# A tower of four blocks: the third block's recurrence with its forget gate in PSUM, and fewer unread products in three norms

## The chip, the cores and the metric

The kernel runs on one core of a Trainium2 chip. The metric is the time of one execution in device microseconds; a kernel's time is the median of its runs. Before the change three runs gave 730.91, 731.91 and 733.72 us, so the median is 731.91.

The core has five engines that work side by side and meet at semaphores: TensorE (PE, with its weight loads PEld), VectorE (DVE), ScalarE (ACT), GpSimd (POOL) and SyncE (SP, which here issues transfers). TensorE writes to PSUM, in banks of 512 numbers in each of 128 partitions. The other tensors of the kernel lie in SBUF, most of them in one large tile, `arena`, so many rows of the trace read `arena<-arena`.

## The reference

An image is cut into 16 sequences of 36 tokens, 576 tokens of 256 features. Four blocks follow, each with a sequence layer and an expert layer:

```python
h = h + _L1_attn_ref(_layernorm(h, axis=-1), ...)
h = h + _L1_ffn_ref(_layernorm(h, axis=-1), ...)
h = h + _L2_attn_ref(_layernorm(h, axis=-1), ...)   # the change's recurrence is in here
h = h + _L2_ffn_ref(_layernorm(h, axis=-1), ...)
```

The sequence layer of the third block (L2) is a recurrence with gates on 512 inner features:

```python
f_gate = einsum(ag, w_f); i_gate = einsum(ag, w_i); hidden = einsum(ag, w_h)
diff = softplus(-f_gate) - softplus(-i_gate)
log_f = -softplus(diff)
log_i = -softplus(-diff)
log_tilde_h = log_g(hidden)           # log(h + 0.5) for h >= 0, else log(sigmoid(h))
a_star = cumsum(log_f, axis=1)
log_h0_b = cumlogsumexp(log_i + log_tilde_h - a_star, axis=1)
h_t = exp(a_star + log_h0_b)
h = (h_t[:, -1:, :] + skip * act) * silu(z)
out = einsum('bse,de->bsd', h, w_down) + b_down
```

Outside the logarithms this is h_t = f h_(t-1) + i g, with f = sigmoid(-diff), i = 1 - f and g = max(hidden + 0.5, sigmoid(hidden)); only the last h_t of each sequence is read.

## The kernel before

All 576 tokens stay in SBUF. Each layer begins with a norm, in the same way: VectorE takes the statistics of five token tiles (`variances`, L1773), ScalarE their inverse root, VectorE writes the normalised tiles one by one (`norm_to_xh`, L1799), TensorE transposes each (`transpose_x`, L621) and ScalarE copies the result from PSUM into `XT` (`xt_copy`, L1295 or, scaled, L1300). The first product of the layer reads `XT`. While VectorE works at the norm, TensorE runs products that nobody reads (`warm`, 128x512 in bf16): `keep_warm(turns, bank, root)` runs four in each turn of a loop, then waits for the variances if `root` is given, and runs two more. Which engine is waited for in a norm so hangs on the number of turns. In the first block's expert layer (`ffn0`) the norm's products go to a router; the layer's rows are then sent to their experts, and weights are loaded per block of rows, both issued behind the router.

In the third block's recurrence the 512 features lie in four chunks (m = 0 to 3) of 128 partitions and 576 tokens. `df` holds hidden, `xm` the logarithm's difference and later h_t, `fi` the gates i (index 1) and f (index 0), `zz` silu(z), `ac` the activation. For each chunk:

- ScalarE takes three sigmoids: of hidden, into PSUM (`SP_`, L1612), and of -xm and xm, into `fi` (L1615).
- VectorE forms max(hidden + 0.5, sigmoid) (L2462), multiplies by the gate i (L2466), sets f to zero at the first token of each sequence (L2470), so that the 16 sequences run in one scan, and scans (L2472).
- GpSimd multiplies `zz` by the last h_t of each sequence (L1731), for chunks 0 to 2; VectorE does this for chunk 3 (L2475).
- TensorE multiplies the result with `w_down` (ten products of 128x256 a chunk), after the products of the skip path, in the order of the chunks.

The semaphores: `sig` counts ScalarE's sigmoids, `g_max` VectorE's maxima (and its last product), `gates_read` the scans, `h2_ready` GpSimd's products. VectorE, ScalarE and GpSimd run their lists in the order in which the code is written. TensorE's part waits for GpSimd three times and for VectorE at last:

```python
for k in range(KI):
    if k < KI - 1:
        pe.wait_ge(sem("h2_ready"), k + 1)
    else:
        pe.wait_ge(sem("g_max"), KI + 1)
    for j in range(NT):
        last = mm(TM(j), df[:, k, tsl(j)], wdn_s[:, k, :], False, k == KI - 1)
```

Of the kernel before, what the change touches and what calls it, by code (L numbers as in the profile page):

```python
# [20 lines left out]
ALU = mybir.AluOpType  # L21
ACT = mybir.ActivationFunctionType
# [3 lines left out]
T = NB * L  # L26
# [7 lines left out]
TH = T // 2  # L34
# [9 lines left out]
KI = INNER // 128  # L44
# [108 lines left out]
def tower(nc, patches, w_tok, w_rnn, w_moe0, b2_moe0, w_in, w_x, w_dt, w_out, w_l1, be2_l1, w_up, w_gates, w_down,  # L153
# [3 lines left out]
    with ctx:  # L157
        def sb(name, shape, dt=F32):
            return ctx.enter_context(nc.sbuf_tensor(name, shape, dt))
# [3 lines left out]
        def sem(name):  # L163
            if name not in sems:
                sems[name] = ctx.enter_context(nc.semaphore(name))
            return sems[name]


        PS = ctx.enter_context(nc.psum_tensor("PS", [128, 8, 512], F32))
# [49 lines left out]
        root_mul, root_add, root = ([sb(f"{x}{n}", [TT, NT, n]) for n in (4, 5, 6)] for x in ("root_mul", "root_add", "root"))  # L219
# [32 lines left out]
        def part(at, *shape):  # L252
            n = int(np.prod(shape))
            assert at + n <= ARENA, (at + n, ARENA)
            names = "abcd"[:len(shape)]
            if len(shape) == 1:
                return arena[:, at:at + n]
            return arena[:, at:at + n].rearrange(f"p ({' '.join(names)}) -> p {' '.join(names)}",
                                                 **dict(zip(names, shape)))
# [77 lines left out]
        xm = part(0, KI, T)  # L337
# [8 lines left out]
        df = part(o2 + U2, KI, T)  # L346
        fi = part(o2 + 2 * U2, KI, 2, T)
# [5 lines left out]
            at = 4 * ((m + 1) % 2) + 2 * g  # L353
            return PS[:, at:at + 2, 0:TH]

        def SP_(m):
            return PS[:, 2 * (m % 2):2 * (m % 2) + 2, 0:TH]

        x_small = [wrnn_s[0:HB, :, :, :].rearrange("p a k d -> p (a k d)")[:, 0:ALIKE * XW].rearrange("p (u d) -> p u d", d=XW),
                   TMP[0:HB, :, :].rearrange("p j d -> p (j d)")[:, 0:(NT - 1) * XW].rearrange("p (u d) -> p u d", d=XW)]  # L360
# [65 lines left out]
        def by_seq(x):  # L426
            return x.rearrange("p (b l) -> p b l", l=L)
# [168 lines left out]
        def _(pe):  # L596
# [3 lines left out]
            def idle_products(n, bank=7, width=512):  # L600

                for _ in range(n):
                    mm(PS[:, bank, 0:width], warm[:, 0:128], warm[:, 0:width])

            def keep_warm(turns, bank=7, root=None):

                with pe.Fori(0, turns):
                    idle_products(4, bank)
                if root:
                    pe.wait_ge(sem("var_ready"), root)  # L610
                    idle_products(2, bank)
# [335 lines left out]
            def combined_weights():  # L947

                pe.wait_ge(sem("ld_l1a"), 64)
                for m in range(KD):  # L950
                    for k in range(KD):
                        last = nc.tensor.transpose(PS[:, 0, D * m + 128 * k:D * m + 128 * (k + 1)],
                                                   win_s[:, k, 128 * m:128 * (m + 1)], ident[:, :])
                last.then_inc(sem("wc_psum"), 1)
                pe.wait_ge(sem("wc_copied"), 1)
                for q in range(KD):
                    for m in range(KD):
                        last = mm(PS[:, 1, D * q:D * (q + 1)], wx_s[:, m, 128 * q:128 * (q + 1)], winT[:, m, :], m == 0, m == KD - 1)
                last.then_inc(sem("wc_psum"), 1)
                for k in range(KD):  # L960
                    for m in range(KD):
                        last = mm(PS[:, 2, 2 * NS * k:2 * NS * (k + 1)], winT[:, m, 128 * k:128 * (k + 1)],
                                  wx_s[:, m, D:D + 2 * NS], m == 0, m == KD - 1)
                last.then_inc(sem("wc_psum"), 1)
                pe.wait_ge(sem("wc_copied"), 2)
                for k in range(KD):
                    for q in range(KD):
                        last = mm(PS[:, 3, D * k:D * (k + 1)], wx_s[:, q, 128 * k:128 * (k + 1)], wdt_s[:, q, :], q == 0, q == KD - 1)
                last.then_inc(sem("wc_psum"), 1)

            combined_weights()
            keep_warm(6, root=3)
            pe.wait_ge(sem("wc_copied"), 4)
            transpose_x("ffn0")
            pe.wait_ge(sem("dve_set"), 1)
# [180 lines left out]
            last_sums()  # L1156


            keep_warm(3, 5, root=15)
            transpose_x("attn2")  # L1160
            pe.wait_ge(sem("ld_l2a"), 48)
            pe.wait_ge(sem("xt_ready"), 3 * SUB["attn2"] + 3)
# [65 lines left out]
            routed("ffn2")  # L1228


            keep_warm(3, 3, root=17)
            transpose_x("attn3")
            pe.wait_ge(sem("ld_lru"), 32)
            pe.wait_ge(sem("xt_ready"), 3 * SUB["attn3"] + 3)
# [30 lines left out]
        def _(act):  # L1265
# [294 lines left out]
            def two(x):  # L1560
                return x.rearrange("p (h t) -> p h t", h=2)
# [45 lines left out]
            act.wait_ge(sem("gates_read"), KI)  # L1607
            for m in range(KI):
                act.wait_ge(sem("hidden_act" if m < 2 else "hidden_dve"), m % 2 + 1)
                if m >= 2:  # L1610
                    act.wait_ge(sem("g_max"), m - 1)
                nc.scalar.activation(SP_(m), two(df[:, m, :]), ACT.Sigmoid).then_inc(sem("sig"), 1)  # L1612
                act.wait_ge(sem("diff_ready"), m + 1)
                for g, sign in ((1, -1.0), (0, 1.0)):
                    nc.scalar.activation(fi[:, m, g], xm[:, m, :], ACT.Sigmoid, scale=sign).then_inc(sem("sig"), 1)  # L1615

            xt_copy("ffn2")
            gate_exp("ffn2")
# [12 lines left out]
        def _(pool):  # L1631
# [9 lines left out]
            g = nc.gpsimd  # L1641
# [86 lines left out]
                ln_diff(m)  # L1728
            for m in range(KI - 1):
                pool.wait_ge(sem("gates_read"), KI + m + 1)  # L1730
                nc.gpsimd.tensor_tensor(by_seq(df[:, m, :]), by_seq(zz[:, m, :]),  # L1731
                                        by_seq(xm[:, m, :])[:, :, L - 1:L].to_broadcast([128, NB, L]), ALU.mult)\
                    .then_inc(sem("h2_ready"), 1)
# [7 lines left out]
        def _(dve):  # L1741
            v = nc.vector
            chain = [0]

            def link(ins):

                chain[0] += 1
                ins.then_inc(sem("dve_step"), 1)
                dve.wait_ge(sem("dve_step"), chain[0])

            def mark(ins):

                chain[0] += 1
                ins.then_inc(sem("dve_step"), 1)

            def join():
                dve.wait_ge(sem("dve_step"), chain[0])
# [677 lines left out]
            def two(x):  # L2435
                return x.rearrange("p (h t) -> p h t", h=2)
# [22 lines left out]
            for m in range(KI):  # L2459

                dve.wait_ge(sem("sig"), 3 * m + 1)
                v.scalar_tensor_tensor(two(df[:, m, :]), two(df[:, m, :]), 0.5, SP_(m), ALU.add, ALU.max)\  # L2462
                    .then_inc(sem("g_max"), 1)
                dve.wait_ge(sem("g_max"), m + 1)
                dve.wait_ge(sem("sig"), 3 * m + 2)
                mark(v.tensor_tensor(df[:, m, :], df[:, m, :], fi[:, m, 1], ALU.mult))  # L2466
                if m == 0:
                    gate_diff(KI - 1)
                dve.wait_ge(sem("sig"), 3 * m + 3)
                mark(v.memset(by_seq(fi[:, m, 0])[:, :, 0:1], 0.0))  # L2470
                join()
                v.tensor_tensor_scan(xm[:, m, :], fi[:, m, 0], df[:, m, :], 0.0, ALU.mult, ALU.add)\  # L2472
                    .then_inc(sem("gates_read"), 1)
            dve.wait_ge(sem("gates_read"), 2 * KI)
            v.tensor_tensor(by_seq(df[:, KI - 1, :]), by_seq(zz[:, KI - 1, :]),  # L2475
# [213 lines left out]
```

## Time and profile before

| | us |
|---|---|
| median of three runs | 731.91 (730.91 to 733.72) |
| the profiled execution | 733.01 |
| its span in the trace | 731.2 |
| TensorE busy | 674.4 (92% of the span) |
| VectorE busy | 345.1 (47%) |
| ScalarE busy | 257.5 (35%) |
| GpSimd busy | 141.0 (19%) |

The span is the stretch from the first instruction to the last in one profiled execution; that execution took 1.8 us more than its span. Busy shares are averages over many stages. TensorE's 92% holds its unread products, so it does not say that TensorE is the limit everywhere; which engine is waited for has to be read stage by stage, from the engines' timelines.

### The profile page before, as it was taken

The page shows a single profiled execution, that of the slowest core. Times are in us where ns is not written, and L with a number is a line of the kernel's source. Part 1 is how long each engine was busy: PE and PEld are TensorE (multiplying, and loading weights), DVE is VectorE, ACT ScalarE, POOL GpSimd, SP SyncE. Part 2 cuts the span into 40 slices and gives each one's busy share as a digit, 9 for nine tenths or more (in the row PEclk, how much of TensorE's full clock was granted, in tenths as well). Part 3 has the DMA queues.
Part 4 walks back from the last instruction along what each step waited for, and adds up shares of the span by engine and source line. Part 5 has one row for each costly group of instructions (what it writes and reads, how often), then busy time and mean ns, then how long its engine had stood idle before and what let it go on. Part 6 is the DMA issues. An engine that isn't in the chain of part 4 may idle for free.

```text
span 731.2 us, 15951 instructions
## 1 busy us (share of the span) xinstructions
PE 674.4 (92%) x6465; PEld 519.9 (71%) x6465; DVE 345.1 (47%) x1033; ACT 257.5 (35%) x643; POOL 141.0 (19%) x114
## 2 busy tenths in 40 slices
PE   8998899899866698998989999999999999999997
PEld 6666588786523356875755678888986567998996
DVE  3427560005899987568668641211117762211114
ACT  0533344553633335573792222222210212222221
POOL 2000010004099700130061221111100040111110
PEclk9999999999999999999999999999999999999999
DMA  8990089935545330000003889999347047999923
GB/s 307 396 324 18 8 311 367 384 120 190 183 125 146 100 131 1 0 1 1 0 1 116 312 291 345 378 364 368 141 141 305 1 169 250 353 377 356 356 88 104
DMA packets 30196, 144.97 MB, mean 198 GB/s; under 512 B 4592, under 2 KB 14640, under 8 KB 23600
## 3 DMA queue, kind: packets, MB, share of 16 engines
q1 hardware_dynamic: 26352, 136.31, 51.3%
q0 software_dynamic: 2624, 6.71, 2.6%
q10 hardware_dynamic: 1152, 0.98, 0.4%
q8 instruction: 49, 0.80, 0.4%
q14 instruction: 19, 0.16, 0.1%
HBM read 133.19 MB, written 10.79 MB: 197 GB/s over the span
## 4 chain that ended last, share of the span: by engine, by line
PE 69%; DVE 10%; DMA 6%; ACT 5%; issue 5%; POOL 2%; SPq 1%; DVEq 0%; ACTq 0%; POOLq 0%
PE PS L598 66%; DVE arena L2290 4%; DMA y_slots<-arena 2%; PE PS L657 2%; DMA x_slots<-XHW,posu 1%; DMA arena<-bc_scratch 1%; DMA gatew<-gate_w 1%; SPq L442 1%; PE PS L621 1%; DMA arena<-x_slots 1%; POOL arena L1697 1%; ACT XT L1295 1%; POOL x_slots L1662 1%; DVE arena L2466 0%; PE PS L1086 0%
## 5 line engine op out<-in xcount | busy, mean ns | idle before, releaser
L598 PE MATMUL PS<-arena 128*64 128x64 f32 (+4 forms) x3090 | 249.0, 265 | 10.8 <-issue 2.5
L598 PEld LDWEIGHTS PS<-arena 128*64 128x64 f32 (+1 forms) x3090 | 210.6, 154 | 39.2 <-issue 14.9
L2053 DVE TENSOR_TENSOR arena<-arena,PS 128x384 f32<-128x384 f32 (+1 forms) x66 | 26.9, 407 | 174.0 <-ACT arena L1339 174.0
L1339 ACT ACTIVATE arena<-PS 128x384 f32<-128x384 f32 (+1 forms) x66 | 27.2, 413 | 132.8 <-PE PS L598 132.8
L598 PE MATMUL PS<-warm 128*128 128x512 bf16 (+2 forms) x309 | 70.2, 353 | 1.8 <-POOL warm L1632 1.3
L1675 POOL DMA_INDIRECT y_tok<-arena,yto x32 | 29.7, 927 | 194.2 <-ACT arena L1356 90.5
L598 PE MATMUL PS<-arena,ident 128*128 128x512 f32 (+1 forms) x128 | 39.9, 461 | 18.6 <-POOL arena L1697 18.6
L1697 POOL TENSOR_TENSOR arena<-arena 128x1152 f32<-128x1152 f32 (+1 forms) x15 | 50.3, 3356 | 23.4 <-DVE arena L2290 20.0
L1662 POOL DMA_INDIRECT x_slots<-XHW,posu x25 | 24.1, 966 | 154.0 <-DVE posu L1967 147.3
L598 PE MATMUL PS<-arena,wsh 128*64 128x64 f32 (+3 forms) x680 | 50.5, 250 | 2.9 <-ACT arena L1331 2.3
L598 PEld LDWEIGHTS PS<-arena,wsh 128*64 128x64 f32 (+1 forms) x680 | 45.5, 159 | 6.3 <-issue 3.3
L598 PEld LDWEIGHTS PS<-warm 128*128 128x128 bf16 (+1 forms) x309 | 27.3, 101 | 29.6 <-issue 6.0
L598 PEld LDWEIGHTS PS<-arena,ident 128*128 128x128 f32 x128 | 18.9, 198 | 39.3 <-POOL arena L1697 30.3
L2290 DVE TENSOR_TENSOR_SCAN arena<-PS,arena 128x576 f32<-128x576 f32 x30 | 39.0, 1341 | 0.0
L2074 DVE SCALAR_TENSOR_TENSOR H<-arena,wgt,H 128x256 f32<-128x256 f32 (+1 forms) x15 | 7.2, 481 | 64.2 <-DMA arena<-y_slots,posu 63.6
L1492 ACT ACTIVATE PS<-arena 128x560 f32<-128x560 f32 x32 | 23.3, 731 | 35.5 <-DVE arena L2290 35.5
L1274 ACT ACTIVATE root_mul<-mv,root_eps 128x15 f32<-128x15 f32 x18 | 5.6, 310 | 78.4 <-DVE mv L1773 78.4
L1766 DVE BATCH_NORM_STATS2 stats<-PS 128x6 f32<-128x256 f32 (+1 forms) x55 | 21.1, 421 | 24.9 <-PE PS L598 24.3
L598 PE MATMUL PS<-wsh,arena 128*64 128x128 f32 (+1 forms) x208 | 28.7, 319 | 0.0
L598 PEld LDWEIGHTS PS<-arena,wrnn_s 128*64 128x64 f32 x560 | 19.3, 137 | 9.6 <-ACT arena L1432 8.8
L598 PE MATMUL PS<-arena,wrnn_s 128*64 128x64 f32 x560 | 24.2, 228 | 2.0 <-ACT arena L1432 0.4
L598 PE MATMUL PS<-XT,wx 128*128 128x384 f32 (+1 forms) x96 | 25.3, 409 | 0.5 <-ACT arena L1356 0.5
(328 smaller groups left out, 952.3 us busy)
## 6 DMA issues: line engine op xcount, KB each, us to landing
arena<-w_moe SPq DMA_DIRECT2D x24, 2176.0 KB, 9.7
arena<-w_moe SPq DMA_DIRECT2D x9, 2052.0 KB, 14.6
wsh<-w_moe SPq DMA_DIRECT2D x8, 2176.0 KB, 10.3
arena<-bc_scratch SPq DMA_DIRECT2D x32, 288.0 KB, 3.8
wsh<-w_moe SPq DMA_DIRECT2D x3, 2052.0 KB, 13.2
wx<-w_moe SPq DMA_DIRECT2D x1, 2176.0 KB, 19.1
wx<-w_sh SPq DMA_DIRECT2D x1, 2176.0 KB, 10.6
arena<-x_slots SPq DMA_DIRECT2D x2, 1032.0 KB, 5.2
```

The lines of the kernel that those rows point to most:

```text
L442: sp.dma_start(dst, src).then_inc(sem("ld_" + name), 16)
L598: return nc.tensor.matmul(out_, l, r, start=start, stop=stop, skip_group_check=True)
L621: last = nc.tensor.transpose(PS[:, j // 2, at:at + n_], XH[0:n_, j, 128 * d:128 * (d + 1)], ident[0:n_, 0:n_])
L657: last = nc.tensor.transpose(PS[:, 7 - p, SB * d:SB * d + n_], rows_of(name, b)[:, 128 * d:128 * (d + 1)], ident[0:n_, 0:n_])
L1339: nc.scalar.activation(firsts(sg_s[x][:, 0:3 * SB], n_), firsts(PS[:, 2 * x, 0:3 * SB], n_), ACT.Silu)\
L1492: nc.scalar.activation(inner(dA[d]), inner(dl[:, d, :]), ACT.Exp, scale=A_s[:, d, bass.ds(n, 1)])\
L1662: pool.indirect_dma_start(x_slots, bass.IndirectOffsetOnAxis(ap=posu[0:TILE_N[j], k, j:j + 1], axis=0), tile(XHW, j), None).then_inc(sem(" ...
L1675: pool.indirect_dma_start(y_tok, bass.IndirectOffsetOnAxis(ap=yto[0:n_, u:u + 1], axis=0), y_s[p][0:n_, :], None).then_inc(sem(f"back{p}") ...
L1697: nc.gpsimd.tensor_tensor(hC[:, n % 2, d, :], hs_[:, n % 2, d, :], bcC[:, n:n + 1, :].to_broadcast([128, half - 2, T]), ALU.mult)\
L1766: mark(v.bn_stats(tile(stats, j), src))
L2053: ins = v.tensor_tensor(firsts(hid_b[x][:, 0:full], n_), firsts(sg_s[x][:, 0:full], n_), firsts(PS[:, 2 * x + 1, 0:full], n_), ALU.mult)
L2290: v.tensor_tensor_scan(hs_[:, n % 2, d], dA[d], dBx[:, n % 2, d], 0.0, ALU.mult, ALU.add)\
```

## The change

Two things are edited. In three norms `keep_warm` runs fewer turns: that of the first expert layer (`ffn0`, `root=3`) 3 and not 6, that of the third block's sequence layer (`attn2`, `root=15`) 2 and not 3, and that of the fourth block's sequence layer (`attn3`, `root=17`) 2 and not 3. In the recurrence, the sigmoid of hidden goes into `fi[:, m, 0]` in SBUF, and the forget gate f into PSUM, in one of two places by turns (`F_`). `g_max` now counts VectorE's products with the gate i. GpSimd's product for chunk m waits, besides the scan of chunk m, for VectorE's product of chunk m + 1.

```diff
-        def SP_(m):
-            return PS[:, 2 * (m % 2):2 * (m % 2) + 2, 0:TH]
+        def F_(m):
+            return PS[:, 2 * (m % 2):2 * (m % 2) + 2, :].rearrange("p b c -> p (b c)")[:, 0:T]
...
-            keep_warm(6, root=3)
+            keep_warm(3, root=3)
...
-            keep_warm(3, 5, root=15)
+            keep_warm(2, 5, root=15)
...
-            keep_warm(3, 3, root=17)
+            keep_warm(2, 3, root=17)
...
                 act.wait_ge(sem("hidden_act" if m < 2 else "hidden_dve"), m % 2 + 1)
+                act.wait_ge(sem("diff_ready"), m + 1)
+                nc.scalar.activation(fi[:, m, 0], df[:, m, :], ACT.Sigmoid).then_inc(sem("sig"), 1)
+                nc.scalar.activation(fi[:, m, 1], xm[:, m, :], ACT.Sigmoid, scale=-1.0).then_inc(sem("sig"), 1)
                 if m >= 2:
-                    act.wait_ge(sem("g_max"), m - 1)
-                nc.scalar.activation(SP_(m), two(df[:, m, :]), ACT.Sigmoid).then_inc(sem("sig"), 1)
-                act.wait_ge(sem("diff_ready"), m + 1)
-                for g, sign in ((1, -1.0), (0, 1.0)):
-                    nc.scalar.activation(fi[:, m, g], xm[:, m, :], ACT.Sigmoid, scale=sign).then_inc(sem("sig"), 1)
+                    act.wait_ge(sem("gates_read"), KI + m - 1)
+                nc.scalar.activation(F_(m), xm[:, m, :], ACT.Sigmoid).then_inc(sem("sig"), 1)
...
                 pool.wait_ge(sem("gates_read"), KI + m + 1)
+                pool.wait_ge(sem("g_max"), m + 2)
...
                 dve.wait_ge(sem("sig"), 3 * m + 1)
-                v.scalar_tensor_tensor(two(df[:, m, :]), two(df[:, m, :]), 0.5, SP_(m), ALU.add, ALU.max)\
-                    .then_inc(sem("g_max"), 1)
-                dve.wait_ge(sem("g_max"), m + 1)
+                link(v.scalar_tensor_tensor(df[:, m, :], df[:, m, :], 0.5, fi[:, m, 0], ALU.add, ALU.max))
                 dve.wait_ge(sem("sig"), 3 * m + 2)
-                mark(v.tensor_tensor(df[:, m, :], df[:, m, :], fi[:, m, 1], ALU.mult))
+                v.tensor_tensor(df[:, m, :], df[:, m, :], fi[:, m, 1], ALU.mult).then_inc(sem("g_max"), 1)
                 if m == 0:
                     gate_diff(KI - 1)
                 dve.wait_ge(sem("sig"), 3 * m + 3)
-                mark(v.memset(by_seq(fi[:, m, 0])[:, :, 0:1], 0.0))
+                mark(v.memset(by_seq(F_(m))[:, :, 0:1], 0.0))
                 join()
-                v.tensor_tensor_scan(xm[:, m, :], fi[:, m, 0], df[:, m, :], 0.0, ALU.mult, ALU.add)\
+                dve.wait_ge(sem("g_max"), m + 1)
+                v.tensor_tensor_scan(xm[:, m, :], F_(m), df[:, m, :], 0.0, ALU.mult, ALU.add)\
                     .then_inc(sem("gates_read"), 1)
```

VectorE's list at chunks 0 and 1 of the recurrence stood so before (the scan is printed under its instruction's form, SCALAR_TENSOR_TENSOR; L2451 is the difference of the gates for chunk 3):

```order
L2462 SCALAR_TENSOR_TENSOR arena<-arena,PS 128x576 [waits sig]
L2466 TENSOR_TENSOR arena<-arena 128x576 [waits sig,g_max]
L2451 TENSOR_TENSOR arena<-arena 128x576 [waits gates_read,ln_diff]
L2470 MEMSET arena 128x16 [waits sig]
L2472 SCALAR_TENSOR_TENSOR arena<-arena 128x576 [waits dve_step]
L2462 SCALAR_TENSOR_TENSOR arena<-arena,PS 128x576 [waits sig]
L2466 TENSOR_TENSOR arena<-arena 128x576 [waits sig,g_max]
L2470 MEMSET arena 128x16 [waits sig]
L2472 SCALAR_TENSOR_TENSOR arena<-arena 128x576 [waits dve_step]
```

and stands so after the change:

```order
L2463 SCALAR_TENSOR_TENSOR arena<-arena 128x576 [waits sig]
L2465 TENSOR_TENSOR arena<-arena 128x576 [waits sig,dve_step]
L2452 TENSOR_TENSOR arena<-arena 128x576 [waits gates_read,ln_diff]
L2469 MEMSET PS 128x16 [waits sig]
L2472 SCALAR_TENSOR_TENSOR arena<-PS,arena 128x576 [waits g_max,dve_step]
L2463 SCALAR_TENSOR_TENSOR arena<-arena 128x576 [waits sig]
L2465 TENSOR_TENSOR arena<-arena 128x576 [waits sig,dve_step]
L2469 MEMSET PS 128x16 [waits sig]
L2472 SCALAR_TENSOR_TENSOR arena<-PS,arena 128x576 [waits g_max,dve_step]
```

No instruction has changed its place; the PSUM operand has moved from the maximum to the memset and the scan.

On GpSimd, at the end of the recurrence's part of its list (L1722 and L1717 are earlier products of the same layer, L1662 sends rows for the expert layer behind it), one wait is added:

```order
 L1722 TENSOR_TENSOR arena<-arena 128x576 [waits z_read,gates_psum]
 L1717 TENSOR_TENSOR arena<-arena 128x576 [waits g_ln]
-L1731 TENSOR_TENSOR arena<-arena 128x576 [waits gates_read] x3
+L1732 TENSOR_TENSOR arena<-arena 128x576 [waits g_max,gates_read] x3
 L1662 DMA x_slots<-XHW,posu 1664x258 [waits pos_ready]
 L1662 DMA x_slots<-XHW,posu 1664x258 x9
```

The three products stand where they stood, each behind two waits in place of one. TensorE's list has the same rows as before, since the turns of a loop are a number in it; SyncE's is the same.

## Rows read from the trace of the kernel before

**Rows 1.** Page, the chain that ended last, shares of the span by engine.
```profile
PE 69%; DVE 10%; DMA 6%; ACT 5%; issue 5%; POOL 2%; SPq 1%; DVEq 0%; ACTq 0%; POOLq 0%
```
**Rows 2.** Timeline of VectorE in the recurrence: start, duration, line, tiles, [idle before <-releaser].
```profile
379.43 0.76 DVE L2466 TENSOR_TENSOR arena<-arena 128x576 f32<-128x576 f32 x1 [0.27 <-DVE arena L2462]
...
382.20 0.73 DVE L2462 SCALAR_TENSOR_TENSOR arena<-arena,PS 128x576 f32<-128x576 f32 x1
382.96 1.20 DVE L2466 TENSOR_TENSOR arena<-arena 128x576 f32<-128x576 f32 x1
384.12 0.07 DVE L2470 MEMSET arena<- 128x16 f32 x1
...
385.50 0.73 DVE L2462 SCALAR_TENSOR_TENSOR arena<-arena,PS 128x576 f32<-128x576 f32 x1
...
392.22 0.76 DVE L2475 TENSOR_TENSOR arena<-arena 128x576 f32<-128x576 f32 x1
```
**Rows 3.** Timeline of GpSimd in the recurrence, the first of three alike.
```profile
382.36 1.18 POOL L1731 TENSOR_TENSOR arena<-arena 128x576 f32<-128x576 f32 x1 [4.48 <-DVE arena L2472]
```
**Rows 4.** Timeline of TensorE at the end of the recurrence.
```profile
383.92 2.47 PE L598 MATMUL PS<-arena 128*128 128x256 f32 x10
...
390.20 2.57 PE L598 MATMUL PS<-arena 128*128 128x256 f32 x10 [0.73 <-POOL arena L1731]
393.04 2.57 PE L598 MATMUL PS<-arena 128*128 128x256 f32 x10 [0.27 <-DVE arena L2475]
395.54 4.06 PE L598 MATMUL PS<-warm 128*128 128x512 bf16 x18
```
**Rows 5.** VectorE and GpSimd in other layers: two timelines, and a group by line.
```profile
248.53 2.60 DVE L2290 TENSOR_TENSOR_SCAN arena<-PS,arena 128x576 f32<-128x576 f32 x2
...
248.69 2.61 POOL L1697 TENSOR_TENSOR arena<-arena 128x1152 f32<-128x1152 f32 x1 [1.58 <-DVE arena L2282]
...
L2257 DVE SCALAR_TENSOR_TENSOR arena<-arena 128x576 f32<-128x576 f32 x2 | 1.5, 759 | 0.1
```
**Rows 6.** Timelines of three engines in the first changed norm.
```profile
69.20 5.78 PE L598 MATMUL PS<-warm 128*128 128x512 bf16 x26
...
72.89 1.70 DVE L1799 TENSOR_SCALAR XHW<-H,mv,root 128x256 f32<-128x256 f32 x5
...
75.56 1.98 ACT L1300 ACTIVATE XT<-PS,colv 128x256 f32<-128x256 f32 x6 [2.94 <-PE PS L621]
...
77.68 2.44 PE L598 MATMUL PS<-gatew,XT 128*128 128x96 f32 x20 [0.91 <-ACT XT L1300]
```
**Rows 7.** Timelines in the norm before the second block's sequence layer, not changed.
```profile
178.38 1.70 DVE L1799 TENSOR_SCALAR XHW<-H,mv,root 128x256 f32<-128x256 f32 x5
...
179.66 1.42 ACT L1295 ACTIVATE XT<-PS 128x512 f32<-128x512 f32 x3 [1.54 <-PE PS L621]
```
**Rows 8.** Timelines in the norm before the third block's sequence layer.
```profile
337.61 2.34 DVE L1799 TENSOR_SCALAR XHW<-PS,mv,root 128x256 f32<-128x256 f32 x5
...
341.21 2.18 PE L598 MATMUL PS<-XT,arena 128*128 128x288 f32 x8 [0.31 <-ACT XT L1295]
```
**Rows 9.** Timelines in the norm before the fourth block's sequence layer.
```profile
553.00 2.35 DVE L1799 TENSOR_SCALAR XHW<-PS,mv,root 128x256 f32<-128x256 f32 x5
...
556.73 1.45 PE L598 MATMUL PS<-XT,wlru_s 128*128 128x288 f32 x5 [0.36 <-ACT XT L1295]
```
**Rows 10.** Timelines in the second block's second norm, unchanged: one turn, six products.
```profile
274.39 2.34 DVE L1799 TENSOR_SCALAR XHW<-PS,mv,root 128x256 f32<-128x256 f32 x5
...
277.64 0.57 PE L598 MATMUL PS<-gatew,XT 128*128 128x96 f32 x3 [0.27 <-ACT XT L1295]
```
**Rows 11.** Windows: stretch, length, busy by engine, PEclk, DMA share, GB/s.
```profile
69.00:75.00 6.00, 6.00 (x30) 2.84 (x29) 5.28 (x20) 0.90 (x2) 0.00 (x0) 1.00 0.01 1
246.00:251.00 5.00, 2.43 (x8) 1.13 (x8) 4.90 (x4) 2.20 (x3) 3.42 (x2) 1.00 0.38 105
251.80:252.40 0.60, 0.60 (x2) 0.14 (x1) 0.60 (x1) 0.19 (x1) 0.00 (x0) 0.50 0.00 0
```

## The prediction

> **What bounds the kernel now.** I read the page's chain first: TensorE's share says that its program, not the transfers, carries most of the end [rows 1]. But the change touches no product that is read; it touches four places, and in each of them I read the timeline engine by engine, to see who is waited for. In the third block's recurrence the chain is on VectorE: per chunk it runs a maximum, a product, a small memset and a scan without a gap, and one step takes 385.50 - 382.20 = 3.30 us [rows 2]. GpSimd, idle until each scan ends, then makes the skip gate's product of 1.18 us [rows 3], and TensorE takes each up for 2.50 us (393.04 to 395.54) [rows 4]. The last product of TensorE waits for VectorE's own last one, which ends at 392.22 + 0.76 = 392.98, so the handover takes 0.06 us; the third had ended at about 390.20 + 2.50 = 392.70, so TensorE had only 0.34 us to spare there. That small number decides this part. In the three norms the reader is to compare the start of the normalised tiles (L1799) with the start of the first product that reads XT: 4.79 us in the first changed norm, 3.60 and 3.73 in the others [rows 6, 8, 9], against 3.25 in a norm whose program holds less idle work [rows 10].
>
> **First norm, six turns to three.** TensorE runs 26 unread products in 5.78 us, 0.22 each, and they end at about 75.0, though VectorE begins the tiles at 72.89 [rows 6]. With 14 they are over by 69.2 + 14 x 0.22 = 72.3, or 72.8 with the last two held for the variance; the tiles are now what the transposes wait for. The norm before the second block shows that case: ScalarE's first copy of XT starts 179.66 - 178.38 = 1.28 us after the tiles begin [rows 7]. So here it starts at 72.89 + 1.28 = 74.17 and not at 75.56: -1.39 us. The six scaled copies (1.98 us) last as long as before, and the router's products, which follow them, move as much. Whether it reaches the end: the weight loads and row transfers of this expert layer are issued behind its router, and the transfer engines are idle at 0.01 before it [rows 11], so no transfer stands at a fixed time for the gain to run into. I take all of it; the bounds are 0 (the weight stream swallows it) and 1.39.
>
> **The other two norms, three turns to two.** Four products fewer, 0.88 us. Both read their tiles from PSUM, as does the reference norm [rows 10]: 337.61 + 3.25 = 340.86 in place of 341.21, -0.35. In the last the same step gives 553.00 + 3.25 = 556.25 in place of 556.73, -0.48; its first product also waits for a load of weights, so I take the smaller 0.35 for it too. Behind the first stands a stretch of TensorE products, behind the second VectorE's recurrence, which waits for the first two sums, so both arrive whole. Bounds: 0 and these numbers, for the tiles take their time whatever the idle products do.
>
> **The recurrence, on VectorE.** The maximum of h (now L2463) takes its sigmoid from SBUF instead of PSUM; an instruction of that kind with SBUF operands alone takes 0.759 us [rows 5] against 0.73, and to the next start it was already 0.76 (382.20 to 382.96) [rows 2]. ScalarE's three sigmoids only change order and place, and run chunks ahead; f of chunk 2 now waits for the scan of chunk 0, which ends near 382.3, long before it is read at about 386.6. The scan reads f from PSUM: two such scans take 2.60 us [rows 5], 1.30 each, against 385.50 - 384.12 = 1.38 for memset and scan together now, so at most 0.05 a step, which I leave out. The term that counts is the product (L2466, now L2465): 1.20 us in chunk 1 [rows 2], while GpSimd's product, begun at 382.36, is still running until 383.54 [rows 3]. VectorE's last product, of the same shape and with GpSimd idle, takes 0.76 [rows 2]. GpSimd is now held until the next chunk's product is done, so I give the product 0.76: 0.44 a step in chunks 1, 2 and 3, together 1.32 us off VectorE's chain. That it stays at 1.20 is the other bound.
>
> What GpSimd then does to the scan, the rows show too: with its product of twice the size beginning 0.16 us after a scan from PSUM, the scans take 1.30 each and the product 2.61, of which half is 1.31 [rows 5]. So neither holds the other much. The Trainium skill (SBUF — State Buffer, Who interferes with whom) states that GpSimd and VectorE share a pair of SBUF ports, that an instruction of VectorE with two SBUF inputs contends for it while one with at most one SBUF input does not, and that whoever comes first has it to its end. The product and the PSUM scan agree with it, at 1.20 and 1.30 us; by it the new maximum, with two SBUF inputs, could be held as well, for which no run here has a row; it would not be, and the sum would stand, as long as GpSimd ends 1.18 + 0.06 us after a product and the maximum begins 1.38 after it.
>
> **The recurrence, on GpSimd and TensorE.** This is the wait that the change adds, and I follow it to the end. Chunk 1 begins at 382.20 as before. A step is now 3.30 - 0.44 = 2.86 us, so chunk 3 begins at 382.20 + 5.72 = 387.92, its product ends 0.76 + 0.76 later at 389.44. Only then may GpSimd begin the product of chunk 2: the handover of 0.06 and 1.18 us make 390.68. TensorE begins its third product at 390.74, where it was 390.20, ends it at 393.24, and only then comes to the fourth. VectorE's last product is ready at 392.98 - 1.32 = 391.66 and waits 1.6 us for TensorE. So the fourth begins at 393.24 in place of 393.04: +0.20 us. What was saved on VectorE is given back by the queue behind GpSimd: two products of TensorE, 5.0 us, now stand behind the third product of GpSimd, and that comes later than before. The bounds: -0.07, if the 0.27 us that VectorE waits ahead of chunk 0's product [rows 2] go away, for they lie ahead of all of this; +0.33, if GpSimd's product takes the 1.31 us of [rows 5]; and +1.5, if VectorE's products stay at 1.20 (389.44 becomes 390.76). I take 0.20, since its durations are those of the same instructions.
>
> **Sum.** -1.39 - 0.35 - 0.35 + 0.20 = -1.89 us. The profiled execution lasted 733.01 (span 731.2 and 1.8 around it) and would last 731.1. It lies 1.1 above the median of the three runs, 731.91, so I forecast a median of 730.0, 0.26% less. The three runs themselves span 2.8 us, and 0.5% of the time, 3.7 us, is about what a measurement of this kernel can tell from no change.
>
> **Rivals.**
> 1. The expert layer swallows the first norm's gain: its rows and weights arrive when they did. For it speaks that the layer streams an expert's weights for nearly every block, which could set its pace; against it that these loads are issued behind the router, into idle transfer engines [rows 11]. Then -0.50: 731.4.
> 2. VectorE's saving does come through, because TensorE's last products are not held by GpSimd: then the fourth begins at 391.7, -1.35, and the sum is -3.44: 728.5. For it the chain in the trace, where VectorE comes last; against it the 0.34 us to spare [rows 4].
> 3. The other side: GpSimd and the scan do exclude each other at this place. GpSimd starts 0.06 after the product, the scan, with the memset of 0.07 ahead of it, hardly sooner, so the scan can lose: it then waits for nearly all of 1.18 us, say 1.15, in each of chunks 1 and 2, and the third product of GpSimd is 2.3 us later. Then +2.5 in the recurrence and +0.4 in all: 732.3, slower than before. It decides from 1.05 us a scan on, half of the 2.09 that the norms give. Against it the scans from PSUM under a running GpSimd [rows 5].
> 4. TensorE's clock. After a stretch of 5 us in which TensorE was busy for 2.43, it ran at 0.50 of full speed, its lower level of 1.2 GHz [rows 11]. The change leaves TensorE idle for some 0.5 us ahead of the first norm's tiles and 1.1 us behind the recurrence's unread products, where 0.00 and 0.00 were. If the clock falls in the first router, its products (2.44 us [rows 6]) take twice as long: +2.44 - 1.89 = +0.55, 732.5; if it also falls for the recurrence's last two products, 5.0 us, 737.5, over 0.5% slower. Against it: TensorE waits 0.73 and 0.91 us at [rows 4, 6] and the products behind run at their usual pace.
>
> **How the numbers follow.** The forecast has 0.64, and its own range is 729.0 to 731.3: from the 0.20 that I took, the recurrence's bounds lie 0.27 below and, up to half of the last one, 0.6 above, and I allow 0.7 us for the transfers and the scatter. Rival 1 has 0.13, rival 2 0.09, rival 3 0.08, rival 4 0.06. The range takes in rivals 1 and 3 and the centre of rival 2: 728.4 to 732.5. Faster by over 0.5% is below 728.25: half of rival 2 and the forecast's tail, 0.08. Slower by over 0.5% is above 735.6: half of rival 4, 0.03. The rest, 0.89, is within 0.5%.
>
> **What would show it.** Right: the first copy of XT about 1.3 us behind the first tile in the first norm, the distance from the first tile to the product at 3.3 in the others; VectorE's products (L2465) at 0.76 in all chunks; GpSimd's third product beginning only behind chunk 3's product; TensorE's third and fourth products back to back, with no wait for VectorE between them. Wrong: the fourth product beginning before the third chunk's has run, a maximum (L2463) or scan well over its time, a granted clock under 1 around the routers, or the rows of the first expert layer landing no earlier, counted from the start.

## Result and profile after

The changed kernel took 731.17 us (median of 16 runs, 729.06 to 732.44), the kernel before 732.84 beside it (16 runs, 730.91 to 737.23). The ratio of the two sets of runs is 0.9969, with a 95% interval of 0.9954 to 0.9984: about 2.3 us less, and within 0.5% of before. (It is not the quotient of the two medians, which is 0.9977, 1.67 us less.) Two later comparisons of the same two kernels gave 0.9984 (0.9964 to 1.0005) and 0.9968 (0.9941 to 0.9996). Weighted by one over the square of their intervals, the three make 0.9973 with 0.0011 to either side, 2.0 us less with 0.8 to either side. The forecast was 1.89 us less, and a median of 730.0.

Some lines of the program have new numbers: the maximum is L2463 (L2462 before), the product with the gate i L2465 (L2466), GpSimd's product L1732 (L1731), the normalised tiles L1800 (L1799).

The page of the profiled execution (732.04 us, span 730.2), busy time by engine and the chain that ended last:

```profile
PE 669.4 (92%) x6414; PEld 518.0 (71%) x6445; DVE 343.7 (47%) x1033; ACT 258.5 (35%) x643; POOL 141.2 (19%) x114
...
PE 66%; DVE 13%; DMA 6%; issue 6%; ACT 5%; POOL 1%; SPq 1%; DVEq 0%; ACTq 0%; POOLq 0%
```

TensorE is busy for 5.0 us less, about the 20 unread products of 0.22 us that were taken out (4.4), but that says nothing of the time. In the chain 3% of the span, 22 us, have moved from TensorE to VectorE (against [rows 1]), more than the edits can move. The page does not show this change; the stages do.

The timelines of the three norms after the change (start, duration, engine, line, tiles, idle before and its releaser), to be laid beside [rows 6, 8, 9]:

```profile
68.10 2.54 PE L598 MATMUL PS<-warm 128*128 128x512 bf16 x9
71.02 0.60 PE L598 MATMUL PS<-warm 128*128 128x512 bf16 x2 [0.38 <-DVE mv L1774]
71.58 1.70 DVE L1800 TENSOR_SCALAR XHW<-H,mv,root 128x256 f32<-128x256 f32 x5
72.91 1.99 ACT L1300 ACTIVATE XT<-PS,colv 128x256 f32<-128x256 f32 x6 [1.60 <-PE PS L621]
75.04 2.44 PE L598 MATMUL PS<-gatew,XT 128*128 128x96 f32 x20 [0.92 <-ACT XT L1300]
...
336.51 2.34 DVE L1800 TENSOR_SCALAR XHW<-PS,mv,root 128x256 f32<-128x256 f32 x5
339.81 3.39 PE L598 MATMUL PS<-XT,arena 128*128 128x288 f32 x13 [0.32 <-ACT XT L1295]
...
552.41 2.34 DVE L1800 TENSOR_SCALAR XHW<-PS,mv,root 128x256 f32<-128x256 f32 x5
555.76 2.42 PE L598 MATMUL PS<-XT,wlru_s 128*128 128x288 f32 x9 [0.36 <-ACT XT L1295]
```

In the first norm the unread products are now over about when the tiles begin (71.62 and 71.58; TensorE waits 0.38 us for the variances ahead of its last ones), and the first copy of XT follows 1.33 us behind, not 2.67. From the tiles to the first product that is read it is 3.46 us (4.79 before), 3.30 (3.60) and 3.35 (3.73): -1.33, -0.30 and -0.38.

The timelines of the recurrence, VectorE from the maximum of chunk 1 on, then GpSimd, then TensorE, to be laid beside [rows 2 to 4]:

```profile
380.87 0.73 DVE L2463 SCALAR_TENSOR_TENSOR arena<-arena 128x576 f32<-128x576 f32 x1
381.64 0.76 DVE L2465 TENSOR_TENSOR arena<-arena 128x576 f32<-128x576 f32 x1
382.40 0.07 DVE L2469 MEMSET PS<- 128x16 f32 x1
382.51 1.36 DVE L2472 TENSOR_TENSOR_SCAN arena<-PS,arena 128x576 f32<-128x576 f32 x1
383.78 0.73 DVE L2463 SCALAR_TENSOR_TENSOR arena<-arena 128x576 f32<-128x576 f32 x1
...
387.46 0.76 DVE L2465 TENSOR_TENSOR arena<-arena 128x576 f32<-128x576 f32 x1
...
389.72 0.76 DVE L2475 TENSOR_TENSOR arena<-arena 128x576 f32<-128x576 f32 x1
...
382.54 1.18 POOL L1732 TENSOR_TENSOR arena<-arena 128x576 f32<-128x576 f32 x1 [6.04 <-DVE arena L2465]
385.45 1.18 POOL L1732 TENSOR_TENSOR arena<-arena 128x576 f32<-128x576 f32 x1 [1.73 <-DVE arena L2465]
388.36 1.18 POOL L1732 TENSOR_TENSOR arena<-arena 128x576 f32<-128x576 f32 x1 [1.73 <-DVE arena L2465]
...
383.77 2.57 PE L598 MATMUL PS<-arena 128*128 128x256 f32 x10 [1.07 <-POOL arena L1732]
386.69 2.57 PE L598 MATMUL PS<-arena 128*128 128x256 f32 x10 [0.35 <-POOL arena L1732]
389.60 5.07 PE L598 MATMUL PS<-arena 128*128 128x256 f32 x20 [0.34 <-POOL arena L1732]
394.60 4.06 PE L598 MATMUL PS<-warm 128*128 128x512 bf16 x18
```

VectorE's products take 0.76 us each, and its last one is done at 390.48, 9.61 behind the start of chunk 1's maximum (before: 392.98 - 382.20 = 10.78). Yet TensorE's products are over 394.60 - 380.87 = 13.73 us behind that start, where it was 395.54 - 382.20 = 13.34. The third and fourth product stand in one row of 20, with no wait between them: what VectorE saved is not waited for by anyone. A narrow margin keeps it saved: GpSimd's first product ends at 382.54 + 1.18 = 383.72, and the next maximum, which now has two SBUF inputs, begins 0.06 us later, at 383.78, where the prediction had 0.14 us between them.

Two windows of the changed kernel, the first router and the recurrence's end (busy time by engine, granted clock, transfer share, GB/s):

```profile
72.00:80.00 8.00, 6.27 (x44) 4.63 (x45) 3.40 (x24) 3.51 (x8) 0.00 (x0) 1.00 0.01 3
380.00:396.00 16.00, 14.03 (x57) 8.10 (x58) 12.88 (x20) 4.76 (x7) 3.54 (x3) 1.00 0.08 16
```

The granted clock is 1.00 in both, in spite of the idle 0.38 us in the norm and the 1.07 us ahead of the recurrence's products.

### The profile page after: what moved, and what is told of

Same layout as the page of the kernel before. It is cut to its first block, busy times and chain, and to the rows that moved or that the text cites. A ratio compares the mean times of both kernels' runs of the same rounds, so it can differ in the third digit from the quotient of the medians.

```text
span 730.2 us, 15878 instructions
## 1 busy us (share of the span) xinstructions
PE 669.4 (92%) x6414; PEld 518.0 (71%) x6445; DVE 343.7 (47%) x1033; ACT 258.5 (35%) x643; POOL 141.2 (19%) x114
## 4 chain that ended last, share of the span: by engine, by line
PE 66%; DVE 13%; DMA 6%; issue 6%; ACT 5%; POOL 1%; SPq 1%; DVEq 0%; ACTq 0%; POOLq 0%
PE PS L598 63%; DVE arena L2291 5%; DMA y_slots<-arena 2%; PE PS L657 2%; DMA x_slots<-XHW,posu 1%; PE PS L621 1%; DVE stats L1767 1%; SPq L442 1%; DMA gatew<-gate_w 1%; DMA arena<-x_slots 1%; DMA arena<-bc_scratch 1%; ACT XT L1295 1%; POOL x_slots L1662 1%; PE PS L1086 0%; ACT arena L1601 0%
## 5 line engine op out<-in xcount | busy, mean ns | idle before, releaser
L598 PE MATMUL PS<-warm 128*128 128x512 bf16 (+2 forms) x258 | 62.0, 347 | 4.7 <-POOL warm L1632 1.3
L598 PE MATMUL PS<-arena,ident 128*128 128x512 f32 (+1 forms) x128 | 38.4, 445 | 20.2 <-POOL arena L1697 20.2
L1662 POOL DMA_INDIRECT x_slots<-XHW,posu x25 | 24.2, 968 | 151.7 <-DVE posu L1968 145.0
L598 PEld LDWEIGHTS PS<-warm 128*128 128x128 bf16 (+1 forms) x289 | 25.2, 101 | 27.9 <-issue 6.0
```

The costliest lines, as they stand in the source:

```text
L598: return nc.tensor.matmul(out_, l, r, start=start, stop=stop, skip_group_check=True)
L1662: pool.indirect_dma_start(x_slots, bass.IndirectOffsetOnAxis(ap=posu[0:TILE_N[j], k, j:j + 1], axis=0), tile(XHW, j), None).then_inc(sem(" ...
```

## Experiments

Edits are shown against the changed kernel. "Recurrence" is the time from the start of chunk 1's maximum to the end of TensorE's last product there, "stage" that from the third block's first product on XT to the normalised tiles of its expert layer.

| run | ratio to before | 95% interval | recurrence | stage |
|---|---|---|---|---|
| before | 1 | | 13.34 | 57.69 |
| after | 0.9969 | 0.9954 to 0.9984 | 13.73 | 58.15 |
| e1_recurrence | 0.9985 | 0.9958 to 1.0012 | 13.73 | 58.14 |
| e2_norms | 0.9972 | 0.9945 to 0.9999 | 13.34 | 57.70 |
| e3_first12 | 1.0070 | 1.0047 to 1.0093 | 13.74 | 58.13 |
| e4_third_free | 0.9948 | 0.9925 to 0.9970 | 13.32 | 57.72 |
| e5_no_added_wait | one run | | 14.75 | 59.15 |
| e6_wait_only | one run | | 15.61 | 59.96 |
| e7_last6 | 1.0065 | 1.0042 to 1.0088 | 13.73 | 58.14 |
| e8_after_again | 0.9984 | 0.9964 to 1.0005 | 13.74 | 58.13 |
| e9_third_free2 | 0.9971 | 0.9942 to 1.0000 | 13.33 | 57.72 |
| e10_norms2 | 0.9977 | 0.9950 to 1.0005 | 13.34 | 57.69 |
| e11_after3 | 0.9968 | 0.9941 to 0.9996 | 13.73 | 58.12 |

Between runs that have the same code there, the stages repeat within 0.03 us, the times only within some tenths of a per cent. So the recurrence is judged by its stage, and the times say whether the norms arrive.

**The recurrence alone** (e1_recurrence):

```diff
-            keep_warm(3, root=3)
+            keep_warm(6, root=3)
...
-            keep_warm(2, 5, root=15)
+            keep_warm(3, 5, root=15)
...
-            keep_warm(2, 3, root=17)
+            keep_warm(3, 3, root=17)
```

> The changed recurrence alone, with the turns of all three norms as before. My account (the handover to GpSimd sets the recurrence's end): in the trace VectorE's products at 0.76 us in every chunk, TensorE's last product of the recurrence 11.2 us behind the start of chunk 1's maximum, against 10.84 before, so the whole is 0.4 us slower than before, ratio 1.0005, within 0.15% of no change. Rival (VectorE's saving comes through): the last product 9.5 us behind, the whole 1.3 us faster, ratio 0.998.

The stage is 0.45 us longer than before and the recurrence 0.39: VectorE's saving does not come through. The time, 0.9985, can't separate +0.45 us (1.0006) from -1.3 (0.9982); the stage can.

**The norms alone** (e2_norms): the recurrence's lines of the change are taken back, the turns stay at 3, 2 and 2.

> The three shorter norms alone, with the recurrence as before. My account: the norm of the first expert layer gives 1.35 us from the first tile to the router's first product, the other two 0.30 to 0.38 each, and all of it reaches the end: 2.05 us faster than before, ratio 0.9972. Rival (the first expert layer swallows its norm's gain): 0.7 us faster, ratio 0.999.

The norms take 3.45, 3.30 and 3.34 us, as in the changed kernel, -2.0 us together, and the time is 0.9972, 2.0 us less too, though its interval reaches from 0.1 to 4.0 us.

**The first norm made longer** (e3_first12), to see whether the expert layer takes up what happens there:

```diff
-            keep_warm(3, root=3)
+            keep_warm(12, root=3)
```

> The changed kernel with 12 turns of unread products in place of 3 in the first expert layer's norm, so that its tiles wait for TensorE much longer. From the first tile to the router's first product 10.1 us in place of 3.46. My account (what is lost or won ahead of the router reaches the end whole): 6.6 us slower than the changed kernel, 4.7 slower than before, ratio to before 1.0064. Rival (the expert layer's transfers set its pace and swallow it): no slower than before, ratio 0.998 to 1.001; half swallowed would be 1.002.

The timelines of its first norm:

```profile
72.09 1.70 DVE L1800 TENSOR_SCALAR XHW<-H,mv,root 128x256 f32<-128x256 f32 x5
...
82.05 2.22 PE L598 MATMUL PS<-gatew,XT 128*128 128x96 f32 x18 [0.91 <-ACT XT L1300]
```

From tiles to router it is 9.96 us, 6.50 more than in the changed kernel. From its ratio 1.0070 to the changed kernel's 0.9973 it is 0.97%, 7.1 us (1.9 to either side, from the two intervals). Within that interval the delay passes through whole, and the expert layer behind it, from the router to the next norm's tiles, stays at 99.13 us.

**The other two norms made longer** (e7_last6):

```diff
-            keep_warm(2, 5, root=15)
+            keep_warm(6, 5, root=15)
...
-            keep_warm(2, 3, root=17)
+            keep_warm(6, 3, root=17)
```

> The changed kernel with 6 turns in place of 2 in the other two norms. From the first tile to the first product 6.3 us in each, in place of 3.30 and 3.35. My account (both places reach the end whole): 6.0 us slower than the changed kernel, ratio to before 1.006. Rival (one or both are hidden by the work behind): 1.002 or less.

The timelines of these two norms:

```profile
334.11 2.34 DVE L1800 TENSOR_SCALAR XHW<-PS,mv,root 128x256 f32<-128x256 f32 x5
340.30 2.91 PE L598 MATMUL PS<-XT,arena 128*128 128x288 f32 x11 [0.32 <-issue]
...
552.47 2.34 DVE L1800 TENSOR_SCALAR XHW<-PS,mv,root 128x256 f32<-128x256 f32 x5
558.79 2.42 PE L598 MATMUL PS<-XT,wlru_s 128*128 128x288 f32 x9 [0.36 <-ACT XT L1295]
```

They take 6.19 and 6.32 us, 5.86 more together than in the changed kernel; the time is 0.92% more than the changed kernel's 0.9973, 6.7 us (1.9 to either side, from the two intervals). Both norms are on the path.

**GpSimd's third product freed of the added wait** (e4_third_free). If it is this wait that costs the 0.39 us, it must go:

```diff
-                pool.wait_ge(sem("g_max"), m + 2)
+                if m < 2:
+                    pool.wait_ge(sem("g_max"), m + 2)
```

> The changed kernel without the added wait on GpSimd's third product (chunk 2), which the result does not need. My account: GpSimd's third product begins right behind chunk 2's scan and no longer behind chunk 3's product; TensorE's second, third and fourth products then stand back to back, and the fourth begins 0.4 us earlier than in the changed kernel, 10.8 us behind the start of chunk 1's maximum in place of 11.2. VectorE's product of chunk 3 is held by GpSimd (1.2 us or more in place of 0.76), which costs nothing, as VectorE's last product is still ready before TensorE. Whole: 0.4 us faster than the changed kernel, ratio to before 0.9964. Rival (the wait for chunk 3's product is not what holds the third product): no change in that place.

The timelines of VectorE (the maxima of chunks 1 and 3, the product of chunk 3), of GpSimd's third product and of TensorE's last products:

```profile
378.23 0.73 DVE L2464 SCALAR_TENSOR_TENSOR arena<-arena 128x576 f32<-128x576 f32 x1
...
384.06 0.73 DVE L2464 SCALAR_TENSOR_TENSOR arena<-arena 128x576 f32<-128x576 f32 x1
384.82 1.62 DVE L2466 TENSOR_TENSOR arena<-arena 128x576 f32<-128x576 f32 x1
...
384.22 1.61 POOL L1733 TENSOR_TENSOR arena<-arena 128x576 f32<-128x576 f32 x1 [0.22 <-DVE arena L2473]
...
384.05 7.57 PE L598 MATMUL PS<-arena 128*128 128x256 f32 x30 [0.34 <-POOL arena L1733]
391.55 4.06 PE L598 MATMUL PS<-warm 128*128 128x512 bf16 x18
```

GpSimd's third product begins 5.99 us behind chunk 1's maximum and no longer 7.49, and TensorE runs its last three products in one row of 30. The loss is gone: 391.55 - 378.23 = 13.32. It is no gain over before, for TensorE can begin its second product only behind GpSimd's second, 384.05 - 378.23 = 5.82 us after that start, and three products of 2.50 us end at 13.32. The product of GpSimd took 1.61 us, not 1.18: it began 0.16 us after the maximum, which now has both inputs in SBUF. And VectorE's product, begun while GpSimd ran, took 1.62. This is the case for which the prediction had no row: a maximum with two SBUF inputs beside GpSimd. The Trainium skill (SBUF — State Buffer, Who interferes with whom) states that an instruction of VectorE with two SBUF inputs contends with one of GpSimd that reads SBUF, and that the one that comes later waits. The trace agrees, GpSimd being the later one here. By that rule GpSimd waits for the maximum's end, 384.06 + 0.73 = 384.79, and the estimate is 384.79 + 1.18 - 384.22 = 1.75; measured are 1.61.

**The added wait taken out altogether** (e5_no_added_wait):

```diff
-                pool.wait_ge(sem("g_max"), m + 2)
```

> The changed kernel without the added wait on any of GpSimd's three products; the result does not need it. Exclusion of instructions with two SBUF inputs (my account): what the third product showed in the run with the third wait alone taken away holds for all three, GpSimd's products at 1.6 us in place of 1.18, VectorE's products at 1.62 in chunks 1 to 3, a step of 3.77 us, and TensorE's last product of the recurrence about 12.1 us behind the start of chunk 1's maximum (11.23 in the changed kernel, 10.84 before). Rival (only the product is held, as before the change): GpSimd 1.18, products 1.20, TensorE's last product 10.9 behind.

The timelines of VectorE, GpSimd and TensorE, in part:

```profile
381.15 0.73 DVE L2462 SCALAR_TENSOR_TENSOR arena<-arena 128x576 f32<-128x576 f32 x1
381.92 1.62 DVE L2464 TENSOR_TENSOR arena<-arena 128x576 f32<-128x576 f32 x1
...
384.93 0.73 DVE L2462 SCALAR_TENSOR_TENSOR arena<-arena 128x576 f32<-128x576 f32 x1
...
381.31 1.61 POOL L1731 TENSOR_TENSOR arena<-arena 128x576 f32<-128x576 f32 x1 [4.52 <-DVE arena L2471]
...
393.40 2.57 PE L598 MATMUL PS<-arena 128*128 128x256 f32 x10 [0.31 <-DVE arena L2474]
395.90 4.06 PE L598 MATMUL PS<-warm 128*128 128x512 bf16 x18
```

Without the wait the maximum holds GpSimd's product up in every chunk (1.61 us), and that in turn VectorE's product (1.62): a step takes 384.93 - 381.15 = 3.78 us, more than before (3.30), VectorE is last again (TensorE waits 0.31 us for it), and the recurrence takes 395.90 - 381.15 = 14.75 us. So the operands moved without the wait would have cost 1.4 us against before; the wait gives back 1.0 of it. Its one run, 733.28 us beside 732.66 for before, adds nothing to that.

**The added wait without the moved operands** (e6_wait_only): sigmoid of hidden in PSUM and f in SBUF, as before, with the wait kept (the lines that differ from the kernel before, the turns apart):

```diff
+                pool.wait_ge(sem("g_max"), m + 2)
...
-                v.scalar_tensor_tensor(two(df[:, m, :]), two(df[:, m, :]), 0.5, SP_(m), ALU.add, ALU.max)\
-                    .then_inc(sem("g_max"), 1)
-                dve.wait_ge(sem("g_max"), m + 1)
+                link(v.scalar_tensor_tensor(two(df[:, m, :]), two(df[:, m, :]), 0.5, SP_(m), ALU.add, ALU.max))
...
-                mark(v.tensor_tensor(df[:, m, :], df[:, m, :], fi[:, m, 1], ALU.mult))
+                v.tensor_tensor(df[:, m, :], df[:, m, :], fi[:, m, 1], ALU.mult).then_inc(sem("g_max"), 1)
...
+                dve.wait_ge(sem("g_max"), m + 1)
```

> The added wait and the shorter norms, but with the operands where they were: sigmoid of hidden in PSUM, forget gate in SBUF, so that the scan has two SBUF inputs while GpSimd runs. Exclusion: the scan begins 0.03 us ahead of GpSimd's product and holds it; GpSimd's products take 2.3 us or more in place of 1.18, end in the next chunk's product, which takes about 1.2, and TensorE's last product begins some 13 us behind the start of chunk 1's maximum. Rival (the scan's place does not matter): GpSimd 1.18, last product 11.2 behind, as in the changed kernel.

The timelines of VectorE, GpSimd and TensorE:

```profile
379.96 0.73 DVE L2463 SCALAR_TENSOR_TENSOR arena<-arena,PS 128x576 f32<-128x576 f32 x1
...
381.59 1.36 DVE L2472 TENSOR_TENSOR_SCAN arena<-arena 128x576 f32<-128x576 f32 x1
382.86 0.73 DVE L2463 SCALAR_TENSOR_TENSOR arena<-arena,PS 128x576 f32<-128x576 f32 x1
383.63 0.91 DVE L2465 TENSOR_TENSOR arena<-arena 128x576 f32<-128x576 f32 x1
...
381.63 2.29 POOL L1732 TENSOR_TENSOR arena<-arena 128x576 f32<-128x576 f32 x1 [5.98 <-DVE arena L2465]
384.68 2.29 POOL L1732 TENSOR_TENSOR arena<-arena 128x576 f32<-128x576 f32 x1 [0.76 <-DVE arena L2465]
387.73 2.29 POOL L1732 TENSOR_TENSOR arena<-arena 128x576 f32<-128x576 f32 x1 [0.76 <-DVE arena L2465]
...
395.57 4.06 PE L598 MATMUL PS<-warm 128*128 128x512 bf16 x18
```

With two SBUF inputs the scan, begun 0.04 us sooner, has GpSimd's product wait: 2.29 us, 1.11 over its 1.18. In the changed kernel the scan is as little ahead (382.51 and 382.54) and GpSimd takes 1.18; the two differ in the place of f and in that of hidden's sigmoid, and the maximum, which reads the latter, begins only at 382.86. VectorE's product, begun with 0.29 us of GpSimd's to go, takes 0.91, less than the 1.2 expected. The recurrence takes 15.61 us here. So each half alone is slower than both together, 14.75 and 15.61 us against 13.73, and both together are still slower than neither, 13.34.

**The changed kernel again** (e8_after_again), for the scatter of the expert layer and of the time:

> The changed kernel once more, for a second execution of it in the trace. If the 1.5 us by which the first expert layer was longer in its first profile than before was scatter, the layer takes 99 to 101 us here, as in the other runs; if the changed kernel itself makes it longer, 102 again. Ratio to before 0.996 to 0.999.

The layer took 98.61 us here, 0.4 under the range expected for scatter, and 102.22 in the first profile of the same kernel. The ratio is 0.9984. So one profile of this kernel can place the first expert layer's end some 2 us off.

**Three kernels on one chip** (e9_third_free2, e10_norms2, e11_after3), since e4's 0.9948 lay lower than its stages explain:

> The changed kernel with GpSimd's third product freed of the added wait, once more, beside the other two runs of this group. It measured 0.9948 before, 0.0016 lower than its trace's stages explain. Theory (only the stages count: norms -1.33, -0.30, -0.38 and nothing in the recurrence): -2.0 us against the kernel before, 0.9973, and 0.4 us under the changed kernel of the same group. Rival (freeing the third product gains more, by a route that the stages do not show): again near 0.995, some 2 us or 0.003 under the changed kernel. The trace should show the same recurrence, 13.3 us from chunk 1's maximum to the end of the last product, in both cases.

> The shorter norms alone, the recurrence as before, once more. By the stages it gains the same 2.0 us as the kernel with the third product freed, so both should stand within 0.001 of each other, near 0.9973. If the freed third product had a gain of its own, this one would stand 0.002 to 0.003 above that kernel.

> The changed kernel beside the other two: by the stages -1.33 -0.30 -0.38 +0.45 = -1.56 us, 0.9979, so 0.0006 above the other two, which the intervals of some 0.002 cannot separate. Were the recurrence's loss larger than the stage shows (rival: 1.5 us or more), it would stand at 1.000, 0.002 or more above the norms alone.

0.9971, 0.9977 and 0.9968: the lower time did not come again, and the recurrence's 0.4 us between these kernels lies below what the times can tell. No version tried stands clearly under the changed kernel.

## Why the prediction came out as it did

**The three norms: right.** -1.33, -0.30 and -0.38 us are measured where -1.39, -0.35 and -0.35 were forecast. The first copy of XT comes 1.33 us behind the tiles, where [rows 7] had 1.28, and the products 3.30 and 3.35 behind, where [rows 10] had 3.25: a norm that is taken as the model lies within 0.1 us of the others. In the last norm the prediction had -0.48 and took the smaller -0.35 because of a load of weights; the profile names ScalarE's copy as what the first product waits for last, before and after (0.36 us), not the load, so that this figure came near the measured -0.38 by luck.

**They reach the end: right, and rival 1 falls.** In the first profile after, the next norm's tiles (177.26) come only 1.12 us sooner than before, and the first norm's tiles had come 1.31 sooner already, before any edit; between them the layer had lengthened from 100.70 to 102.22. By that profile alone rival 1 would look true. But its condition, rows and weights that arrive when they did, is not met. The chain that ended last shows GpSimd's first issue for the rows and the row transfer that it then follows, before and after the change:

```profile
89.41 1.17 POOL x_slots L1662
...
94.71 9.91 DMA x_slots<-XHW,posu
...
86.77 1.16 POOL x_slots L1662
...
92.08 9.86 DMA x_slots<-XHW,posu
```

GpSimd issues 2.64 us sooner, the 1.31 from before the norm and the 1.33 of the norm, and the rows have landed at 101.94, not at 104.62. Before, after and in e3_first12, GpSimd's first issue comes 11.73 us behind the router's first product. SyncE's first load of weights there is issued at 90.30 and not at 92.94, 2.64 us sooner too. So what lengthened the layer in that profile came after these. Over ten profiles of kernels with three turns the layer takes 98.61 to 102.22 us, on average 100.06; with six turns it took 100.70 and 99.03, with twelve 99.13. Its length scatters and shows no trace of the turns, though two profiles with six are few. The times decide: rival 1 leaves -1.55 + 1.33 = -0.22 us, 0.9997, outside the 0.9962 to 0.9984 of the three comparisons; the stages' sum, 0.9979, is inside. And the 6.50 us of e3_first12 passed whole within its interval, though that is a delay and not a gain.

**VectorE's saving: right, but for 0.04 us a step.** The products fell to 0.76 us. The step fell to 383.78 - 380.87 = 2.91 us, where 2.86 were forecast: I took 1.20 - 0.76 = 0.44 off, the difference of two durations, but from the start of the product to that of the memset it had been 384.12 - 382.96 = 1.16, and is 0.76 now. That is 0.40.

**Given back behind GpSimd: right, and undersized.** The third product of GpSimd begins behind chunk 3's product, TensorE's third and fourth stand back to back, and VectorE's last product waits 392.10 - 390.48 = 1.6 us for TensorE (the fourth begins at 389.60 + 2.50 = 392.10). The step that was off is the term +0.20: the fourth product begins 389.60 + 2.50 - 380.87 = 11.23 us behind chunk 1's maximum, 10.84 before, so +0.39. Two steps of 0.05 more, and a handover from VectorE to GpSimd of 388.36 - 388.22 = 0.14 in place of 0.06, make 0.18 of the missing 0.19. Chunk 1 itself begins 0.07 us later in the stage (41.06 us behind the first product on XT, 40.99 before), so the stage has +0.46. That is more than the 0.33 given for a slower GpSimd, though GpSimd took its 1.18. The wait ahead of chunk 0's product, which was to give 0.27 us in the best case, stayed at 0.24. e4_third_free shows that the added wait is the cause, for without it on the third product the 0.4 us are gone.

**The sum.** -1.33 - 0.30 - 0.38 + 0.46 = -1.55 us by the stages, forecast -1.89, measured -2.0 with 0.8 to either side. The times can't tell the first two apart, so it is no merit of the forecast that it lies nearer to the third. The forecast median, 730.0, is 1.17 us under the measured 731.17, which lies only 0.13 inside the forecast's own range (729.0 to 731.3); 0.93 of it is the starting point, for the three runs had a median of 731.91 and the sixteen 732.84.

**The other rivals.** Rival 2 falls with TensorE's row of 20. Rival 3 falls: scan and GpSimd's product lie over each other for 1.18 us at 1.36 and 1.18, which by e6_wait_only is due to f in PSUM. With f in SBUF the two do exclude each other, at 1.11 us a chunk, near the 1.15 that the rival had; but it is GpSimd that waits there, not the scan. Rival 4 falls: the granted clock is 1.00 in the first router and at the recurrence's end.

**Open.** Why the first expert layer's length scatters by 3.6 us among profiles was not tried.

## What to carry to other kernels

Before a saving on one engine is counted, follow the last wait of the stage: here VectorE got 1.2 us faster and TensorE still ended 0.4 us later, since two of its products stood behind one that GpSimd now began later. Take steps from start to start in the timeline, not from durations, where instructions overlap by a few hundredths. And compare stages between marks that lie close to the edit: counted from the start of the program, a layer of transfers had moved by more than the change was worth.

## What was not expected of the hardware

Which of VectorE and GpSimd is held up goes by who is first, even by 0.04 us, and by where the operands lie: GpSimd's product of 1.18 us took 1.61 when it began 0.16 us behind a maximum with both inputs in SBUF, 2.29 when it began 0.04 us behind a scan with both inputs in SBUF, and 1.18 when it began 0.03 us behind the same scan with one input in PSUM. VectorE's product of 0.76 us, begun while GpSimd had 0.6 us (before) or 1.0 us (e5_no_added_wait) to go, took 1.20 and 1.62: each time the later one ended as if it had waited for nearly all of the earlier one's rest.
